# Convolution attention: batch steps written out, padded buffers owned by the layer and cleared during the projections

**Profile.** How to read it: one execution, slowest core, us unless ns; L and a number is a source line. 1 busy time by engine, 2 the same in 40 slices (tenths; PEclk the granted TensorE clock), 3 DMA queues, 4 the chain that set the end, 5 groups by cost and what they waited for, 6 DMA issues and landing times. The chain is left out here.

```text
span 5858.5 us, 126679 instructions
## 1 busy us (share of the span) xinstructions
PE 4655.3 (79%) x47659; PEld 2592.5 (44%) x47786; DVE 3493.2 (60%) x9656; ACT 3085.7 (53%) x5792; POOL 1316.2 (22%) x903
## 2 busy tenths in 40 slices
PE   3899999994874799999935885534999999999856
PEld 1333333331221698889835564321333333434324
DVE  5888888873565344444422333025877777777648
ACT  1688888884773233333313443111566666666654
POOL 0111111101660100000035001343444443434112
PEclk6899999996885899999957897765899999999965
DMA  4444444410102322222114221214544444454100
GB/s 107 86 86 86 86 86 86 86 38 21 45 28 76 82 69 64 66 68 64 50 59 121 84 80 31 78 52 121 134 116 104 117 98 118 113 114 115 35 4 14
DMA packets 351099, 452.53 MB, mean 77 GB/s; under 512 B 32104, under 2 KB 270608, under 8 KB 350560
## 3 DMA queue, kind: packets, MB, share of 16 engines
q1 hardware_dynamic: 324720, 354.85, 25.7%
q0 software_dynamic: 25856, 90.29, 5.7%
HBM read 308.40 MB, written 124.05 MB: 74 GB/s over the span
## 5 line engine op out<-in xcount | busy, mean ns | idle before, releaser
L678 ACT ACTIVATE L_at_E<-L_at_ring 128x512 f32<-128x512 f32 (+1 forms) x3328 | 1805.5, 594 | 710.7 <-PE L_at_ring L834 667.6
L743 DVE CUSTOM_DVE_ANT_0 L_at_junk<-L_at_mx,L_at_MB 128x401 bf16<-128x401 f32 x2048 | 1058.6, 574 | 360.4 <-PE L_at_mx L890 321.4
L867 PE MATMUL L_at_o<-L_at_E,L_at_V 128*9 128x256 f32 x13312 | 1051.4, 387 | 19.9 <-issue 11.9
L748 DVE TENSOR_REDUCE L_at_mpart<-L_at_mx 128x2 f32<-128x802 f32 x1024 | 967.9, 989 | 165.3 <-PE L_at_mx L884 157.9
L2816 PE MATMUL L_at_c_ps<-L_at_band,L_at_A 128*128 128x129 f32 x6144 | 741.0, 277 | 15.5 <-issue 14.1
L834 PE MATMUL L_at_ring<-L_at_QE,L_at_K 50*64 50x256 bf16 (+2 forms) x9728 | 678.6, 275 | 73.0 <-issue 26.8
L2816 PEld LDWEIGHTS L_at_c_ps<-L_at_band,L_at_A 128*128 128x128 f32 x6144 | 713.3, 193 | 38.6 <-DVE L_at_mx L2969 18.1
L834 PEld LDWEIGHTS L_at_ring<-L_at_QE,L_at_K 50*64 50x64 bf16 (+2 forms) x9728 | 337.4, 105 | 472.9 <-ACT L_at_E L678 245.5
L2969 DVE CUSTOM_DVE_ANT_0 L_at_E<-L_at_c_ps,L_at_neg 128x256 f32<-128x256 f32 x512 | 197.0, 422 | 482.0 <-PE L_at_c_ps L2816 480.3
L890 PE MATMUL L_at_mx<-L_at_K,L_at_QE 48*64 48x401 bf16 x4096 | 425.4, 359 | 55.4 <-DMA L_at_QE<-L_qs 36.5
L2921 ACT ACTIVATE L_at_ET<-L_at_t_ps 128x512 f32<-128x512 f32 x256 | 153.0, 598 | 579.8 <-PE L_at_t_ps L2829 579.8
(11 more groups left out here) (443 smaller groups left out, 6489.3 us busy)
## 6 DMA issues: line engine op xcount, KB each, us to landing
L_ks<-L_at_kpart SPq DMA_DIRECT2D x192, 400.2 KB, 4.6
L_at_K<-L_ks SPq DMA_DIRECT2D x128, 600.4 KB, 10.2
L_at_band<-L_taps SPq DMA_DIRECT2D x128, 390.0 KB, 3.4
L_at_ctx<-in_ctxT_dram SPq DMA_DIRECT2D x32, 800.5 KB, 4.6
L_at_mask_in<-in_mask_dram POOLq DMA_DIRECT2D x32, 800.5 KB, 9.0
L_at_mask_in<-in_maskT_dram POOLq DMA_DIRECT2D x32, 768.0 KB, 6.3
L2a_at_ctxT<-in_ctxT_dram SPq DMA_DIRECT2D x16, 800.5 KB, 6.0
L_qs<-L_q_part SPq DMA_DIRECT2D x96, 128.0 KB
```

The costliest lines, as they stand in the source:

```text
L678: nc.scalar.activation(E[slot % NE_BUF][0:rows, g, :, :], bank(slot, "s", g)[0:rows, :].rearrange("p (e q) -> p e q", e=2), ACT.Exp, scale ...
L743: nc.vector.tensor_tensor_reduce(out=junk[:, 2 * (k % 2) + g, :], in0=mx_ps[k % 2][:, g, 0:CH], in1=MB[1 - s.u][:, qt, at:at + CH], scale= ...
L748: nc.vector.tensor_reduce(mpart[:, p // HALF, :, col, j], mx_ps[k % 2][:, :, 0:CH], axis=AX.X, op=ALU.max).then_inc(top_done, 1)
L867: last = nc.tensor.matmul(o_ps[32 * k:32 * k + HD + 1, 0:S], V[u][0:rows, t, 4 * quad + k, :], E[slot % NE_BUF][0:rows, k % 2, k // 2, :], ...
```

**Starting point.**

| what | before |
|---|---|
| time, median of three runs | 5864.07 us |
| profiled execution | 5860.57 us, span 5858.5 us |
| TensorE matmul busy | 4655.3 us (79% of the span) |
| VectorE busy | 3493.2 us (60%) |
| ScalarE busy | 3085.7 us (53%) |
| GpSimd busy | 1316.2 us (22%) |
| convolution matmuls, line 2816 | 741.0 us, 6144 of them, from 1950.0 to 2922.7 us |
| mean granted TensorE clock | 0.877 |

**Reference program.**

```python
q = (x @ Wq).reshape(B, T, H, hd).transpose(0, 2, 1, 3)      # B 16, T 256, H 16, hd 8
k, v = ...                                                   # the same with Wk, Wv
attn = jnp.einsum('bhqd,bhkd->bhqk', q, k) * scale
kernels = jax.nn.softmax(kp.reshape(B, H, 9), axis=-1).reshape(B * H, 1, 3, 3)   # kp from the context
attn0 = jnp.where(mask, 0.0, attn).reshape(1, B * H, T, T)
attn = lax.conv_general_dilated(attn0, kernels, window_strides=(1, 1), padding=((1, 1), (1, 1)),
                                feature_group_count=B * H, ...)
attn = jnp.where(mask, -jnp.inf, attn.reshape(B, H, T, T))
out = jnp.einsum('bhqk,bhkd->bhqd', jax.nn.softmax(attn, axis=-1), v)
return out.transpose(0, 2, 1, 3).reshape(B, T, D) @ proj_W + proj_b
```

**Change tried.** The six padded buffers are allocated by the layer, beside V, so that they live through the projection stage, where GpSimd clears them; the projection stage does not end before they are cleared. The attention stage has no clearing and no wait for it. The engine loop over batches 1 to 14 becomes a Python loop, so that each batch has instructions of its own, with constant counts and addresses.

```diff
-def head_operands_stage(nc, stage, jobs):
+def head_operands_stage(nc, stage, jobs, clear=()):
...
             for u in range(2):
                 sp.wait_ge(stored[u], 16 * NTERM * NJ * NC // 2)
+            if clear:
+                sp.wait_ge(cleared, len(clear))
+
+        @block.gpsimd
+        def _(pool):
+            for t in clear:
+                nc.gpsimd.memset(t, 0.0).then_inc(cleared, 1)
...
-def conv_attention_stage(nc, stage, A, R, V, qs, ks, taps):
+def conv_attention_stage(nc, stage, A, R, V, K6, Q6, A0, qs, ks, taps):
...
-            with engine.Fori(0, (B - 2) // 2) as r:
-                for v in range(2):
-                    emit(Count(r, 2, 1 + v), (1 + v) % 2, False, False)
-            emit(Count(None, 0, B - 1), 1, False, True)
+            for b in range(1, B):
+                emit(Count(None, 0, b), b % 2, False, b == B - 1)
...
         def _(sp):
...
-            sp.wait_ge(cleared, NCLEAR)
...
         def _(pool):
-            for t in K6 + Q6:
-                nc.gpsimd.memset(t[:, :, :], 0.0).then_inc(cleared, 1)
-            for t in A0:
-                nc.gpsimd.memset(t[:, :, :, :], 0.0).then_inc(cleared, 1)
...
-            pool.wait_ge(cleared, NCLEAR)
...
         def _(pe):
             pe.wait_ge(w_loaded, 4 * 16)
-            pe.wait_ge(cleared, NCLEAR)
...
         def _(dve):
             dve.wait_ge(w_loaded, 4 * 16)
-            dve.wait_ge(cleared, NCLEAR)
...
         V = sc.sb("V", [P, NT, H, HD + 1])
+        K6 = [sc.sb(f"K6{u}", [P, NPAIR, S], BF16) for u in range(2)]
+        Q6 = [sc.sb(f"Q6{u}", [P, H, S], BF16) for u in range(2)]
+        A0 = [sc.sb(f"A0{u}", [P, 2, QT, S + 2]) for u in range(2)]
...
             head_operands_stage(nc, f"{name}_qk", [(XT, A[f"{name}_wq"], None, qs, Q_PART),
-                                                   (XR, A[f"{name}_wk"], None, ks, K_PART)])
+                                                   (XR, A[f"{name}_wk"], None, ks, K_PART)],
+                                clear=[t[:, :, :] for t in K6 + Q6] + [t[:, :, :, :] for t in A0])
```

More of the change, by code:

```diff
@@ L279, in head_operands_stage @@
         ps = [sc.ps(f"ps{u}", [P, C]) for u in range(2)]
-        w_loaded, proj, biased, step = (sc.sem(n) for n in ("w_loaded", "proj", "biased", "step"))
+        w_loaded, proj, biased, step, cleared = (sc.sem(n) for n in ("w_loaded", "proj", "biased", "step", "cleared"))
         stored = [sc.sem(f"stored{u}") for u in range(2)]
@@ L2675 @@
 BAND = P + 2
-def conv_attention_stage(nc, stage, A, R, V, qs, ks, taps):
+def conv_attention_stage(nc, stage, A, R, V, K6, Q6, A0, qs, ks, taps):
     SCALE = float(HD) ** -0.5
     X = R["X"]
-    QP = S + 2
     NET = 8
@@ L2688, in conv_attention_stage @@
         neg = sc.sb("neg", [P, QT, S])
-        K6 = [sc.sb(f"K6{u}", [P, NPAIR, S], BF16) for u in range(2)]
-        Q6 = [sc.sb(f"Q6{u}", [P, H, S], BF16) for u in range(2)]
         band = [sc.sb(f"band{k}", [P, 2, 3, BAND]) for k in range(NSLOTS)]
-        A0 = [sc.sb(f"A0{u}", [P, 2, QT, QP]) for u in range(2)]
         E = [sc.sb(f"E{u}", [P, QT, S]) for u in range(2)]
@@ L2708, in conv_attention_stage @@
         v_copied, o_cleared, o_copied, o_full = (sc.sem(n) for n in ("v_copied", "o_cleared", "o_copied", "o_full"))
-        w_loaded, cleared, masks = (sc.sem(n) for n in ("w_loaded", "cleared", "masks"))
+        w_loaded, masks = sc.sem("w_loaded"), sc.sem("masks")
         kq_loaded = [sc.sem(f"kq_loaded{u}") for u in range(2)]
@@ L2719, in conv_attention_stage @@
         block = sc.block()
-        NCLEAR = 6
         def run(engine, emit):
             emit(Count(None, 0, 0), 0, True, False)
-            with engine.Fori(0, (B - 2) // 2) as r:
-                for v in range(2):
-                    emit(Count(r, 2, 1 + v), (1 + v) % 2, False, False)
-            emit(Count(None, 0, B - 1), 1, False, True)
+            for b in range(1, B):
+                emit(Count(None, 0, b), b % 2, False, b == B - 1)
         @block.sync
@@ L3066, in conv_attention_layer @@
             head_operands_stage(nc, f"{name}_qk", [(XT, A[f"{name}_wq"], None, qs, Q_PART),
-                                                   (XR, A[f"{name}_wk"], None, ks, K_PART)])
+                                                   (XR, A[f"{name}_wk"], None, ks, K_PART)],
+                                clear=[t[:, :, :] for t in K6 + Q6] + [t[:, :, :, :] for t in A0])
             head_values_stage(nc, f"{name}_v", XT, A[f"{name}_wv"], V)
-        conv_attention_stage(nc, f"{name}_at", A, R, V, qs, ks, taps.rearrange("b h i w -> (b h) i w"))
+        conv_attention_stage(nc, f"{name}_at", A, R, V, K6, Q6, A0, qs, ks, taps.rearrange("b h i w -> (b h) i w"))
 def first_moe_layer(nc, name, A, R):
```

**Estimate beforehand.** The prediction took TensorE to set the pace in L1's attention stage. Its terms, 10 + 13 + 1 less about 1, gave 23 us: 5864 - 23 = 5841 us, between 5824 and 5856 us.

**After the run.** Run time stayed within half a per cent, down by 0.49%.

The kernel with the change takes 5836.07 us, the median of nine runs (5826.82 to 5845.51); the kernel before takes 5864.07 us beside it. The ratio is 0.9951, with a 95% interval of 0.9938 to 0.9963: 28 us or 0.5% faster.

What follows compares the result with a forecast made beforehand.

Steps and rivals of the forecast that it cites:

- the start of the stage: L1's attention stage: key loads no longer wait for GpSimd's clearing, so scores start 10 us earlier.
- the gaps at the loop's jumps: L1's attention batches: TensorE's six unexplained idle times, 14.1 us in all, go nearly whole; 12 to 14 us, summed as 13.
- constant counts: L1's attention batches: constant counts save a little on the sequencers, mostly hidden; 1 us in the sum.
- The loop's term: L1's attention batches written out: 13 us from TensorE's idle gaps, and 1 us from constant counts.
- the clearing's price: L1's projection stage: VectorE may lose a microsecond or two beside GpSimd's moved fills; less about 1 us in the sum.
- The rival: L1's written-out batches: instruction fetches stall TensorE three times per batch, 99 us in all, giving 5940 us; slower, chance 0.07.

**Why the prediction was right, and where its sizes were off.**

The prediction (5841 us, between 5824 and 5856) held: 5836.07 us against 5864.07, ratio 0.9951 (0.9938 to 0.9963). It added up 10 us for the start of the stage, 13 for the gaps at the loop's jumps and 1 for constant counts, less 1 for the moved clearing, 23 us in all. By the profiles these were 10.8, 19.9 (gaps and counts together) and 3.7 us. The loop's term was too small by some 6 us and the clearing's price by 2.7, so part of the closeness is luck: the two misses work against each other.

**The main cause is TensorE's own back jump.** In the kernel before, TensorE sets the pace of the attention stage, and at each of the six taken jumps of the loop its branch takes 3.8 us at the median (0.05 us on the other engines) and the array stands idle for 2.1 to 2.5 us. From one batch to the next it is 59.58 us without a jump, and the six jumps (the loop's edges) add 20.4 us to that; with the batches written out every batch takes 59.58 us. With the loop written out and the clearing left where it was, the kernel took 5841.72 us (ratio 0.9959, 0.9944 to 0.9975). The layer, from its layer norm to the next one, took 1115.4 us before and 1088.0 with the full change. With the clearing moved and TensorE's batches alone written out it took 1088.1 us; with the clearing moved and the loop kept on all engines, 1111.1.

**The loop's term was right in its mechanism and too small.** The prediction took the 14.1 us that TensorE stood idle with no cause shown and forecast 12 to 14 us back, with one more for constant counts. The stage gave back 19.9 us from its first scores to its end. What was missed is what comes behind some gaps: in three of the six, the granted clock fell from 1.00 to about 0.50, from 2.4 to 1.2 GHz, behind 2.2 to 2.4 us of idleness, and the next 24 matmuls took 4.4 to 4.6 us in place of 2.94, 1.5 to 1.6 us more each time. That cost is counted as busy time and stands in no wait. The microsecond for constant counts was not there: in the loop and out of it a batch without an edge takes 59.58 us.

**The start was right.** The prediction read 10.5 us from the hold of the first load of keys and forecast scores 10 us earlier; from the first load of the stage to the first scores it went from 19.9 to 9.0 us (9.7 to 9.8 us in the other three kernels without the clearing there).

**The price of the moved clearing was too small.** The prediction gave VectorE a loss of a microsecond or two beside GpSimd's fills. Layer norm and projections together took 3.7 us longer, 102.3 against 98.6 us, because two casts of 0.43 us took 2.83 and 2.97 us beside a fill, at the head of the projections. In the three kernels that clear there, the two stages took 102.3 to 102.4 us; in the three that do not, 97.6 to 98.6. With the fills moved one stage further ahead, beside the layer norm, the casts were 0.43 us again and the two stages took 97.6 us. The Trainium skill, "SBUF — State Buffer", section "SBUF: two separate sides", says that VectorE and GpSimd share one pair of ports, which an instruction holds to its end and which VectorE needs in its fast two-port modes. The trace agrees: each of the two casts ended 0.3 us after the fill that it ran beside, and the subtraction, which needs 0.69 us for its 512 elements where the cast needs 0.43, was not held up; that the cast runs in a two-port mode is inferred from that difference.

**The rival fell.** The strongest way to a slower kernel was that written-out instructions, each fetched once, stall TensorE as long as a jump of the loop does, three times a batch, for 99 us in all. None of the 14 intervals from batch to batch is longer than 59.59 us.

**What stays open** is how far the loop's length is the reason that this jump is long. In the same program TensorE's taken jumps in the loop of L2's attention take 0.208 us. The loop here holds two batches, some 2,170 matmuls and weight loads (in the kernel after, 60 us hold 551 and 544); a round of L2's loop holds some 410. The Trainium skill, "Runtime: NRT & Kernel Launch", section "Instruction fetch mechanics", gives TensorE room for 2048 instructions, and says that a taken branch to a target outside the fetched pages waits for a DMA, while straight code is fetched ahead. The trace agrees with both halves. At each of the six taken jumps, 3.8 us at the median, an instruction packet is fetched, and TensorE's next matmul starts 1.7 to 1.9 us after it has ended; the rest of a round of this loop has ten more such packets, and six rounds of L2's loop have none. The straight code has 70 of them over its stage and no stall. So the wait at the jump is for a fetch, as far as the times of packets that carry no engine's name can show it; that the length is the reason was argued and not tried with a shorter body.

The stages of the layer sum to -19.9 - 10.8 + 3.7 - 0.3 = -27.4 us (scores to end, start, layer norm and projections, values) in one pair of profiles; the 28 us measured over nine runs agree with it.

**What to carry to other kernels.**

Look at a loop's closing branch on the engine that sets the pace, and at the intervals between once-a-round instructions, not at the waits alone: here the waits showed 14.1 us and the edges cost 20.4 us, since the clock fell behind some of them. Here it was enough to write out the loop of that one engine. A fill moved to an idle GpSimd need not be free: beside VectorE's casts it cost 3.7 us here, and beside the layer norm's statistics nothing that can be seen.

**What was not expected.**

- One loop's taken branch took 3.8 us on TensorE and 0.05 us on the other four engines, and 0.2 us on TensorE in another loop of the same program.
- Behind an idle gap of 2.1 to 2.5 us the granted clock fell to about 0.50 in some cases and not in others (three edges of six before, four of six with the loop kept and the clearing moved), though TensorE was busy without a break before it. In the kernel before, it fell behind a gap of 2.22 us and stayed at 1.00 behind one of 2.51 us.
- Fills on GpSimd and casts on VectorE held each other up: the fills of Q took 7.25 us against 6.96, those of A 2.40 against 1.86, and two casts about 2.5 us more each. The 3.7 us that this cost are a third of the 10.8 us that the moved clearing saved at the start of the attention stage.
